# A masked attention layer on one core: its loads and stores placed anew in the steps of the schedule

## The chip, the cores and the metric

The kernel runs on one core of a Trainium2 chip. The core has five engines with a list of instructions each: PE (TensorE, matrix products), DVE (VectorE), ACT (ScalarE), POOL (GpSimd) and SP (SyncE), which here issues every load and store of the attention. The engines wait for each other by semaphores. Sixteen DMA engines move the data. The metric is the time of one execution on the device in microseconds (us); smaller is better. Names of instructions and lines (L709 is line 709) are those of the kernel before, unless said otherwise.

## The reference, cut to what matters

```python
def layer(inputs, adj, Wq, bq, Wk, bk, Wv, bv, Wo, bo):   # inputs (16, 1024, 512), 8 heads of 64
    q = (inputs @ Wq + bq).reshape(bs, n, N_HEADS, HEAD_DIM)
    k = (inputs @ Wk + bk).reshape(bs, n, N_HEADS, HEAD_DIM)
    v = (inputs @ Wv + bv).reshape(bs, n, N_HEADS, HEAD_DIM)
    logits = jnp.einsum('bqhd,bkhd->bhqk', q, k) / np.sqrt(HEAD_DIM)
    logits = jnp.where((adj > 0)[:, None, :, :], logits, NEG_INF)
    attn = jax.nn.softmax(logits, axis=-1)
    out = jnp.einsum('bhqk,bkhd->bqhd', attn, v).reshape(bs, n, EMBED_DIM) @ Wo + bo
    return jax.nn.relu(out)
x = _layernorm(x + layer(x, adj, ...), axis=-1)
```

All is in float32; adj is 16 x 1024 x 1024 integers.

## The kernel before

The program has two parts. `project` makes q, k and v of all 16 batches and writes them to memory (the first 1100 us or so). `attend` is the rest, and the change is in it alone.

`attend` runs through 16 batches x 8 heads. One head of one batch is a *unit* of T = 4 *steps*; a batch has 32 steps, and there are 512 in all. In a step two tiles of 128 queries are taken against all 1024 keys: PE makes the scores (`scores`, L693, 12 matmuls), DVE adds the mask and takes the row extremum (L890, twice), ACT the exponential with the row sums (L778, twice), DVE transposes the probabilities (L900, twice). PE multiplies the transposed probabilities of the unit before with v (`mix`, L709) in three chunks, in the steps 0, 1 and 2 of a unit, 96, 96 and 64 of its passes each; ACT copies the result out (L793).

Beside that runs the output of the batch before, one tile of 128 rows per unit. In the order of the steps (for a tile whose slot is s, `out_slot`, L333, always the last step of a unit): ACT `split_high` L798 and POOL `split_low` L620 (s-1), PE `project_out` L722 and L725 (s), ACT `clip` L804 and POOL `add_x` L627, which adds the residual from `x_res` (s+1), ACT `total` L809 (s+2), POOL `centre` L632 and ACT `squares` L816 (s+3), POOL `finish` L638 to L643 (s+4), store L536 (s+6). POOL also makes one mask tile of the next batch per unit (`make_mask`, L598 and L600, step 0), the reciprocal of the row sums (`invert`, L606, step 3) and, once per pair of heads, `combine` (L613 and L616, step 1): it adds the halves and multiplies with `inv_b`, the reciprocals that DVE turned, SP wrote to memory (L514) and SP read back for all rows (L521).

Every engine has its own list, written out by hand: `rounds(slot)` calls that engine's `slot(b, par, t)` for each step, and the order of the calls in `slot` is the order of its instructions. Each helper begins with `until(...)`, a wait on a semaphore; the engine's later work stands behind that wait. `outs_of(b, t, shift)` gives the tiles whose slot plus shift is step t, `masks_of` the mask tiles likewise. SP's list is one row of DMA issues on one queue. Per unit it moves 3840 KB:

- q of the unit 2 x 256 KB, k 2 x 512 KB (`load_qk`, L491 and L494; the two halves e are the two query halves, k is loaded for each), into one of two buffers, after the scores of the unit that used the buffer (`scored`)
- v in three chunks of 384, 384 and 256 KB, four issues each (`load_v`, L503), each after the chunk of `mix` that used the room (`part_mixed`)
- the mask tile 512 KB (`load_adj`, L527), after POOL has read the one before (`edges_made`)
- the residual tile 256 KB (`load_x`, L531), after `squares` of the tile before (`ready`)
- the reciprocals: four small stores and 256 KB back (`store_inv`, `load_inv`)
- the output tile 256 KB (`store`, L536), after `finish` (`finished`)

Of the kernel before, what the change touches and what calls it, by code (L numbers as in the profile page):

```python
# [38 lines left out]
def one(b):  # L39
    return slice(b, b + 1) if isinstance(b, int) else bass.ds(b, 1)  # L40
# [267 lines left out]
def attend(nc, x, adj, wo, bo, qk_all, v_all, inv_all, out):  # L308
# [47 lines left out]
    def there(b, n, per):  # L356
        return not (b is FIRST and n < 0) and not (b is LAST and n >= per)

    with ExitStack() as ctx:
# [125 lines left out]
        def _(sp):  # L485
            def load_qk(b, u, e):

                h = u % HEADS
                rows, of = slice(e * HD, (e + 1) * HD), slice(h % 2 * HD, (h % 2 + 1) * HD)
                until(sp, scored, b, STEPS, (u - 1) * T)  # L490
                sp.dma_start(q_part[rows, u % 2, :, :].bitcast(F32),  # L491
                             qk_all[one(b + u // UNITS), h // 2, of, QH:QL + 1, e * T * P:(e + 1) * T * P]
                             .rearrange("o p w n -> p (o w) n")).then_inc(qk_in[u % 2], 16)
                sp.dma_start(k_part[rows, u % 2, :, :].bitcast(F32),  # L494
                             qk_all[one(b + u // UNITS), h // 2, of, KH:KL + 1, :].rearrange("o p w n -> p (o w) n")
                             ).then_inc(qk_in[u % 2], 16)
# [40 lines left out]

            for e in range(2):
                load_qk(FIRST, 0, e)
# [7 lines left out]
            for c in range(CHUNKS):  # L547
                load_v(FIRST, 0, c)
            for e in range(2):
                load_qk(FIRST, 1, e)  # L550

            def slot(b, par, t):
                u, e = (t + 6) // T, (t + 6) % T
                if e < 2 and there(b, u, UNITS) and not (b is FIRST and u < 2):
                    load_qk(b, u, e)
                u, c = (t - 1) // T, (t - 1) % T
                if c < CHUNKS and 0 <= u < UNITS and not (b == FIRST and u == 0):
                    load_v(b, u, c)
                u = (t - 5) // T
                if (t - 5) % T == 0 and there(b, u, UNITS):  # L560
                    store_inv(b, u)
                u = (t - 6) // T
                if (t - 6) % T == 0 and there(b, u, UNITS):
                    load_inv(b, u)
                for n in masks_of(b, t, -2):
                    load_adj(b, n)
                for o in outs_of(b, t, -1):
                    load_x(b, o)
                for o in outs_of(b, t, 6):
                    store(b, o)  # L570
# [422 lines left out]
```

## Time and profile before

| | before |
|---|---|
| median of 3 runs | 3625.85 us (3624.95 to 3638.51) |
| the profiled execution | 3625.79 us |
| its span in the trace | 3623.7 us |
| mean granted clock of TensorE | 0.986 |
| busy in the span: PE, DVE, ACT, POOL | 3339.9, 2740.3, 2067.6, 1286.2 us |
| DMA | 716.59 MB, mean 198 GB/s |

The span is one execution on the chip; 2.1 us lie around it. The busy times are sums over both parts of the program. They say little by themselves, as in `project` PE is the busy one and in `attend` another; the rows below are taken from `attend`.

### The profile page before, as it was taken

To read this page: it belongs to the slowest core of one execution; us is meant where nothing else is said; L and a number is where in the kernel's file an instruction comes from. 1 tells how busy PE (TensorE), PEld (TensorE's weight loads), DVE (VectorE), ACT (ScalarE), POOL (GpSimd) and SP (SyncE) were. 2 spreads that over 40 slices of the span, in tenths; PEclk is the share of its full clock that TensorE was granted. 3 is DMA by queue.
4 is the path that set the end of the run, shared out by engine and by line. 5 is a ranking of instruction groups with operands and counts; after the bars stand their busy time and mean duration, and the time that the engine had idled before them with its cause. 6 is when DMAs were issued, how large, how long until landed. Compare 5 with 4: busy or idle time off the path is not lost.

```text
span 3623.7 us, 108205 instructions
## 1 busy us (share of the span) xinstructions
PE 3339.9 (92%) x45184; PEld 2451.2 (68%) x45184; DVE 2740.3 (76%) x3663; ACT 2067.6 (57%) x3588; POOL 1286.2 (35%) x1255
## 2 busy tenths in 40 slices
PE   8999999999994789899999999999999998999998
PEld 6888888888883566666666666666666666666666
DVE  3333333333326999999999999999999999999996
ACT  2221221222223667777777777777777777777775
POOL 0000000000001245555555555555555555555445
PEclk9999999999997999999999999999999999999999
DMA  6655656656657778888888888888888888888884
GB/s 199 210 174 177 209 177 181 202 180 186 194 160 190 178 181 213 204 207 214 214 212 211 205 210 204 211 211 207 215 208 208 209 208 208 199 211 207 197 186 134
DMA packets 434509, 716.59 MB, mean 198 GB/s; under 512 B 194176, under 2 KB 194176, under 8 KB 417664
## 3 DMA queue, kind: packets, MB, share of 16 engines
q1 hardware_dynamic: 434048, 710.12, 75.7%
q8 instruction: 328, 5.37, 0.7%
q14 instruction: 133, 1.09, 0.1%
HBM read 508.04 MB, written 201.85 MB: 196 GB/s over the span
## 4 chain that ended last, share of the span: by engine, by line
PE 22%; DVE 19%; issue 8%; DMA 8%; POOL 6%; SPq 6%; ACT 2%; POOLq 0%; DVEq 0%; ACTq 0%
PE mixed L709 8%; PE score L693 8%; DMA x_res<-in_x_dram 7%; DVE prob_first L890 6%; DVE prob_t L900 6%; DVE prob_second L890 5%; PE mixed L725 5%; SPq L503 3%; POOL att L613 2%; POOL att L616 1%; POOL z L627 1%; ACT prob_first L778 1%; SPq L514 1%; POOL mask L600 1%; PE mixed L722 1%
## 5 line engine op out<-in xcount | busy, mean ns | idle before, releaser
L709 PE MATMUL mixed<-prob_t,v_block 32*64 32x256 f32 x32768 | 1027.5, 382 | 53.6 <-issue 52.5
L693 PE MATMUL score<-k_part,q_part 64*128 64x512 f32 x6144 | 864.1, 413 | 169.1 <-DVE neg_max L890 139.4
L709 PEld LDWEIGHTS mixed<-prob_t,v_block 32*64 32x64 f32 x32768 | 719.7, 132 | 325.8 <-issue 215.4
L693 PEld LDWEIGHTS score<-k_part,q_part 64*128 64x128 f32 x6144 | 555.5, 187 | 465.4 <-DVE neg_max L890 276.0
L778 ACT ACTIVATE prob_first<-prob_first,neg_max 128x1024 f32<-128x1024 f32 x512 | 587.2, 1147 | 450.3 <-DVE neg_max L890 448.5
L890 DVE CUSTOM_DVE_ANT_0 prob_first<-score,mask 128x1024 f32<-128x1024 f32 x512 | 609.6, 1191 | 71.4 <-PE score L693 58.8
L224 ACT ACTIVATE out_qk<-bank,bias_qk 128x512 fp32r<-128x512 f32 x256 | 175.8, 688 | 808.0 <-PE bank L184 797.1
L900 DVE STREAM_TRANSPOSE prob_t<-prob_first 128x1024 f32<-128x1024 f32 x512 | 618.2, 1207 | 23.4 <-ACT prob_first L778 23.1
L900 DVE STREAM_TRANSPOSE prob_t<-prob_second 128x1024 f32<-128x1024 f32 x512 | 635.0, 1240 | 0.0
L890 DVE CUSTOM_DVE_ANT_0 prob_second<-score,mask 128x1024 f32<-128x1024 f32 x512 | 624.5, 1220 | 0.0
L778 ACT ACTIVATE prob_second<-prob_second,neg_max 128x1024 f32<-128x1024 f32 x512 | 586.8, 1146 | 1.6
L272 DVE SCALAR_TENSOR_TENSOR out_qk<-bank,bias_qk,out_qk 128x512 fp32r<-128x512 f32 x256 | 191.6, 750 | 428.5 <-ACT out_qk L224 428.5
L627 POOL TENSOR_TENSOR z<-z,x_res 128x512 f32<-128x512 f32 x120 | 155.2, 1294 | 768.6 <-DMA x_res<-in_x_dram 693.6
L587 POOL MEMSET bias_pad<- 128x512 f32 x1 | 0.5, 524 | 1099.6 <-POOLq L54 1099.6
L184 PE MATMUL bank<-xt_hi,w_hi 128*128 128x512 f32 x1024 | 281.7, 397 | 17.3 <-DVE w_lo L288 17.3
L184 PE MATMUL bank<-xt_lo,w_hi 128*128 128x512 f32 x1024 | 281.3, 396 | 0.0
L184 PE MATMUL bank<-xt_hi,w_lo 128*128 128x512 f32 x1024 | 281.3, 396 | 0.0
L280 DVE TENSOR_TENSOR out_v<-bank,bias_v 128x512 f32<-128x512 f32 x128 | 88.5, 692 | 241.9 <-PE bank L184 237.3
L184 PEld LDWEIGHTS bank<-xt_hi,w_hi 128*128 128x128 f32 x1024 | 193.0, 189 | 64.1 <-issue 17.2
L620 POOL TENSOR_TENSOR att_lo<-att,att_hi 128x512 fp32r<-128x512 f32 x120 | 153.9, 1283 | 215.1 <-ACT att_hi L798 215.0
L606 POOL TENSOR_TENSOR row_inv<-row_sum,neg_one 128x8 f32<-128x8 f32 x128 | 212.5, 1660 | 37.0 <-ACT prob_second L778 37.0
L184 PEld LDWEIGHTS bank<-xt_hi,w_lo 128*128 128x128 f32 x1024 | 192.7, 188 | 47.0
(75 smaller groups left out, 3642.3 us busy)
## 6 DMA issues: line engine op xcount, KB each, us to landing
qk_all<-out_qk SPq DMA_DIRECT2D x256, 512.0 KB, 2.8
k_part<-qk_all SPq DMA_DIRECT2D x256, 512.0 KB, 7.5
v_block<-v_all SPq DMA_DIRECT2D x1024, 96.0 KB, 4.1
q_part<-qk_all SPq DMA_DIRECT2D x256, 256.0 KB, 5.7
adj_in<-in_adj_dram SPq DMA_DIRECT2D x120, 512.0 KB, 7.5
x_raw<-in_x_t_dram SPq DMA_DIRECT2D x32, 1024.0 KB, 7.6
v_all<-out_v SPq DMA_DIRECT2D x512, 64.0 KB, 1.7
v_block<-v_all SPq DMA_DIRECT2D x512, 64.0 KB, 8.1
```

What stands on the lines that cost most here:

```text
L184: last = nc.tensor.matmul(out, lhs, rhs, start=n == 0, stop=n == len(terms) - 1)
L224: nc.scalar.activation(out_qk[:, m % QK_RING, 0, :], bank[n % BANKS][:, :], ACT.Identity, bias=bias_qk[:, which, pair:pair + 1]).then_inc( ...
L272: nc.vector.scalar_tensor_tensor(out=out_qk[:, m % QK_RING, 1, :], in0=bank[n % BANKS][:, :], scalar=bias_qk[:, which, pair:pair + 1], in1 ...
L606: nc.gpsimd.tensor_tensor(row_inv[:, 0:QT], row_sum[:, u % 2, :], neg_one[:, :], ALU.pow).then_inc(inverted, 1)
L620: nc.gpsimd.tensor_tensor(att_lo[:, :, :], att_tile(par, o), att_hi[:, :, :].bitcast(F32), ALU.subtract).then_inc(att_lo_done, 1)
L627: nc.gpsimd.tensor_tensor(zo, zo, x_res[:, o % 2, :], ALU.add).then_inc(summed, 1)
L693: last = nc.tensor.matmul(score[e][:, cols], q_part[rows, u % 2, a, s * P:(s + 1) * P], k_part[rows, u % 2, c, cols], start=n == 0, stop=n ...
L709: last = nc.tensor.matmul(mixed[cols, i, 0:QT * BLK], v_block[rows, 2 * j + odd, :], prob_t[rows, u % 2, 2 * j + odd, :, :, :] .rearrange( ...
L725: last = nc.tensor.matmul(outp, parts[a][:, g, :], w[c][:, g, :], start=False, stop=n == len(terms) - 1)
L778: nc.scalar.activation(prob(t, e), prob(t, e), ACT.Exp, bias=neg_max[:, t % RING, e:e + 1], scale=-1.0, accum_out=row_sum[:, u % 2, n:n + ...
L890: nc.vector.tensor_tensor_reduce(out=prob(t, e), in0=score[e][:, :], in1=mask[:, par ^ (t // STEPS), t % T + T * e, :], scale=-SCALE / SHR ...
L900: nc.vector.transpose(prob_t[:, u % 2, :, e, t % T, :], prob(t, e).rearrange("p (j c) -> p j c", j=FJ)).then_inc(turned, 1)
```

## The change

It rewrites SP's list in `attend`. `load_qk` is split into `load_q`, which issues both halves of q at once, and `load_k`, whose half e waits for one and two more steps of `scored`. The order in a step's `slot` becomes: store, v, q or k, reciprocals out, reciprocals in, mask, x. In steps of the schedule, the second half of q goes out one step earlier than before, the halves of k one step later each, the mask tile one step earlier (shift -2 becomes -3), x two steps earlier (-1 becomes -3), the reciprocals' load one step later (t-6 becomes t-7). The store stands first in its step instead of last (shift 6 becomes 5: out of the end of one step into the head of another). The first mask load is issued ahead of the loop.

```diff
--- before.py
+++ after.py
@@ -483,14 +483,21 @@

         @block.sync
         def _(sp):
-            def load_qk(b, u, e):
+            def load_q(b, u):
+
+                h = u % HEADS
+                of = slice(h % 2 * HD, (h % 2 + 1) * HD)
+                until(sp, scored, b, STEPS, (u - 1) * T)
+                for e in range(2):
+                    sp.dma_start(q_part[e * HD:(e + 1) * HD, u % 2, :, :].bitcast(F32),
+                                 qk_all[one(b + u // UNITS), h // 2, of, QH:QL + 1, e * T * P:(e + 1) * T * P]
+                                 .rearrange("o p w n -> p (o w) n")).then_inc(qk_in[u % 2], 16)
+
+            def load_k(b, u, e):

                 h = u % HEADS
                 rows, of = slice(e * HD, (e + 1) * HD), slice(h % 2 * HD, (h % 2 + 1) * HD)
-                until(sp, scored, b, STEPS, (u - 1) * T)
-                sp.dma_start(q_part[rows, u % 2, :, :].bitcast(F32),
-                             qk_all[one(b + u // UNITS), h // 2, of, QH:QL + 1, e * T * P:(e + 1) * T * P]
-                             .rearrange("o p w n -> p (o w) n")).then_inc(qk_in[u % 2], 16)
+                until(sp, scored, b, STEPS, (u - 1) * T + 1 + e)
                 sp.dma_start(k_part[rows, u % 2, :, :].bitcast(F32),
                              qk_all[one(b + u // UNITS), h // 2, of, KH:KL + 1, :].rearrange("o p w n -> p (o w) n")
                              ).then_inc(qk_in[u % 2], 16)
@@ -535,8 +542,9 @@
                 m = (b * QT + o) % Z_RING
                 sp.dma_start(rows_of(out, b + o // QT, o % QT), z[:, m, :]).then_inc(z_free[m], 16)

+            load_q(FIRST, 0)
             for e in range(2):
-                load_qk(FIRST, 0, e)
+                load_k(FIRST, 0, e)
             for t in range(T):
                 for n in (t, t + T):
                     sp.dma_start(adj_first[:, n * N:(n + 1) * N], rows_of(adj, FIRST, n)).then_inc(first_in, 16)
@@ -546,28 +554,33 @@
                 sp.wait_ge(first_in, (t + 1) * 32)
             for c in range(CHUNKS):
                 load_v(FIRST, 0, c)
+            load_q(FIRST, 1)
             for e in range(2):
-                load_qk(FIRST, 1, e)
+                load_k(FIRST, 1, e)
+            load_adj(FIRST, 0)

             def slot(b, par, t):
-                u, e = (t + 6) // T, (t + 6) % T
-                if e < 2 and there(b, u, UNITS) and not (b is FIRST and u < 2):
-                    load_qk(b, u, e)
+                for o in outs_of(b, t, 5):
+                    store(b, o)
                 u, c = (t - 1) // T, (t - 1) % T
                 if c < CHUNKS and 0 <= u < UNITS and not (b == FIRST and u == 0):
                     load_v(b, u, c)
+                u, part = (t + 6) // T, (t + 6) % T
+                if part < 3 and there(b, u, UNITS) and not (b is FIRST and u < 2):
+                    if part == 0:
+                        load_q(b, u)
+                    else:
+                        load_k(b, u, part - 1)
                 u = (t - 5) // T
                 if (t - 5) % T == 0 and there(b, u, UNITS):
                     store_inv(b, u)
-                u = (t - 6) // T
-                if (t - 6) % T == 0 and there(b, u, UNITS):
+                u = (t - 7) // T
+                if (t - 7) % T == 0 and there(b, u, UNITS):
                     load_inv(b, u)
-                for n in masks_of(b, t, -2):
+                for n in masks_of(b, t, -3):
                     load_adj(b, n)
-                for o in outs_of(b, t, -1):
+                for o in outs_of(b, t, -3):
                     load_x(b, o)
-                for o in outs_of(b, t, 6):
-                    store(b, o)
                 if b == LAST and t == STEPS - 1:
                     sp.wait_ge(masked, BATCH * TILES)
                     for o in range(QT):
```

The other engines keep their order. One unit of SP's list in the middle of the program, before (out_dram is the store, qk_all and v_all the q, k and v in memory; what an issue waits for stands in brackets):

```order
L536 DMA out_dram<-z 128x512 [waits finished]
L491 DMA q_part<-qk_all 64x2x512 [waits scored]
L494 DMA k_part<-qk_all 64x2048
L503 DMA v_block<-v_all 32x768 [waits part_mixed]
L503 DMA v_block<-v_all 32x768 x3
L521 DMA inv_b<-inv_all 64x1024 [waits att_kept,inv_out]
L527 DMA adj_in<-in_adj_dram 128x1024 [waits edges_made]
L531 DMA x_res<-in_x_dram 128x512 [waits ready]
L491 DMA q_part<-qk_all 64x2x512 [waits scored]
L494 DMA k_part<-qk_all 64x2048
L503 DMA v_block<-v_all 32x512 [waits part_mixed]
L503 DMA v_block<-v_all 32x512 x3
```

After, from the mask load on:

```order
L534 DMA adj_in<-in_adj_dram 128x1024 [waits edges_made]
L510 DMA v_block<-v_all 32x768 [waits part_mixed]
L510 DMA v_block<-v_all 32x768 x3
L492 DMA q_part<-qk_all 64x2x512 [waits scored]
L492 DMA q_part<-qk_all 64x2x512
L510 DMA v_block<-v_all 32x512 [waits part_mixed]
L510 DMA v_block<-v_all 32x512 x3
L501 DMA k_part<-qk_all 64x2048 [waits scored]
L528 DMA inv_b<-inv_all 64x1024 [waits att_kept,inv_out]
L543 DMA out_dram<-z 128x512 [waits finished]
L501 DMA k_part<-qk_all 64x2048 [waits scored]
L538 DMA x_res<-in_x_dram 128x512 [waits ready]
```

The two q loads stand together now, the k loads apart from them and from each other, and the store stands ahead of the second k load and of x. In KB before, by the steps 1, 2, 3, 0 of a unit: 384 and the store's 256; 256 + 512 + 384 + 256 + 512 + 256; 256 + 512 + 256; none. After: 384 + 512; 384 + 512; 256 + 512 + 256; 256 + 512 + 256.

The start of SP's list, from the loads of the second unit on, before:

```order
L491 DMA q_part<-qk_all 64x2x512
L494 DMA k_part<-qk_all 64x2048
L491 DMA q_part<-qk_all 64x2x512
L494 DMA k_part<-qk_all 64x2048
L527 DMA adj_in<-in_adj_dram 128x1024
L491 DMA q_part<-qk_all 64x2x512 [waits scored]
L494 DMA k_part<-qk_all 64x2048
L527 DMA adj_in<-in_adj_dram 128x1024 [waits edges_made]
```

After:

```order
L492 DMA q_part<-qk_all 64x2x512 x2
L501 DMA k_part<-qk_all 64x2048 [waits scored] x2
L534 DMA adj_in<-in_adj_dram 128x1024
L534 DMA adj_in<-in_adj_dram 128x1024 [waits edges_made]
L492 DMA q_part<-qk_all 64x2x512 [waits scored]
L492 DMA q_part<-qk_all 64x2x512
L501 DMA k_part<-qk_all 64x2048 [waits scored] x2
```

The k loads of the second unit wait for the first scores now, and the first mask load stands behind them.

## Rows read from the trace of the kernel before

**Rows 1.** Windows: us, then each engine's busy us and instructions; clock; DMA share; GB/s.

```profile
1180.00:3560.00 2380.00, 2176.87 (x39431) 1521.62 (x39428) 2293.60 (x3119) 1769.58 (x3199) 1238.67 (x1187) 0.99 0.85 205
2000.00:2500.00 500.00, 460.24 (x8292) 321.29 (x8300) 478.40 (x653) 373.86 (x679) 268.47 (x262) 0.99 0.86 207
```

**Rows 2.** Totals of waits, 1200 to 3550: us in total, times, longest us.

```profile
POOL z L627 <- DMA x_res<-in_x_dram: 684.5, 102, 10.5
...
ACT x_res L816 <- POOL z_mean L632: 87.9, 41, 3.6
...
PE mixed L709 <- issue: 52.0, 48, 2.5
DVE prob_first L890 <- PE score L693: 50.2, 48, 3.5
ACT z L809 <- POOL z L627: 47.2, 45, 3.3
...
ACT att_hi L798 <- POOL att L616: 35.2, 13, 4.0
...
PE mixed L722 <- ACT att_odd L793: 28.4, 27, 3.1
...
DVE prob_t L900 <- ACT prob_first L778: 23.1, 22, 2.8
```

**Rows 3.** Timeline of PE: start, us, work, count, idle time before.

```profile
2342.15 1.66 PE L693 MATMUL score<-k_part,q_part 64*128 64x512 f32 x12
2343.74 1.54 PE L709 MATMUL mixed<-prob_t,v_block 32*64 32x256 f32 x46
2346.82 1.94 PE L709 MATMUL mixed<-prob_t,v_block 32*64 32x256 f32 x50 [1.54 <-issue]
```

**Rows 4.** DMA queues, 2340 to 2349: packets, MB, share of 16 engines.

```profile
q8 instruction: 1, 0.02, 0.9%
```

**Rows 5.** DMA queues, 2344.2 to 2345.6, columns as above.

```profile
q8 instruction: 1, 0.02, 5.6%
```

**Rows 6.** DMA, 2000 to 2500: a queue; issues (count, KB each, median us to landing).

```profile
q8 instruction: 65, 1.06, 1.0%
...
x_res<-in_x_dram SPq DMA_DIRECT2D x26, 256.0 KB, 8.0
```

**Rows 7.** Timeline of all engines, 3145 to 3164.

```profile
3145.24 1.27 POOL L627 TENSOR_TENSOR z<-z,x_res 128x512 f32<-128x512 f32 x1 [9.51 <-DMA x_res<-in_x_dram]
...
3153.49 0.63 ACT L798 ACTIVATE att_hi<-att 128x512 fp32r<-128x512 f32 x1 [3.96 <-POOL att L616]
...
3155.99 1.25 DVE L900 STREAM_TRANSPOSE prob_t<-prob_first 128x1024 f32<-128x1024 f32 x1 [2.74 <-ACT prob_first L778]
...
3163.22 1.23 DVE L890 CUSTOM_DVE_ANT_0 prob_first<-score,mask 128x1024 f32<-128x1024 f32 x1 [1.29 <-PE score L693]
```

**Rows 8.** Timeline of all engines, 2399 to 2418.

```profile
2399.61 1.70 SPq L503 DMA_DIRECT2D v_block<-v_all  x4
...
2401.04 2.85 PE L709 MATMUL mixed<-prob_t,v_block 32*64 32x256 f32 x96
...
2403.41 0.36 SPq L536 DMA_DIRECT2D out_dram<-z  x1
...
2405.13 3.02 SPq L503 DMA_DIRECT2D v_block<-v_all  x4
...
2405.58 1.98 PE L709 MATMUL mixed<-prob_t,v_block 32*64 32x256 f32 x64
...
2409.39 0.43 SPq L531 DMA_DIRECT2D x_res<-in_x_dram  x1
...
2409.68 0.77 POOL L643 TENSOR_SCALAR z<-z,z_mean,inv_std 128x512 f32<-128x512 f32 x1
...
2411.18 6.94 SPq L503 DMA_DIRECT2D v_block<-v_all  x5
...
2414.86 2.85 PE L709 MATMUL mixed<-prob_t,v_block 32*64 32x256 f32 x96
```

## Prediction

> **What bounds the kernel now.** I read the busy table by windows first, then the totals of waits, then two short timelines, then the DMA queues of the same moments. The sum is made against the profiled execution's 3625.8 us (span 3623.7); the median of the three runs, 3625.85, is the same number. The measurement tells a change from none at about 0.5%, 18 us.
>
> The change touches the attention only. In its 2380 us (1180 to 3560) DVE is busy 2293.6 us, so DVE is the bound and only 86.4 us can be won without making DVE's own work shorter [rows 1]. The DMA engines have a share of 0.85 at 205 GB/s there [rows 1], which is high, but no row of the waits names a large wait of PE for a load. Of DVE's 86.4 us the totals of waits name the two large parts: 50.2 us in 48 waits of its first mask-and-max for the scores of PE, and 23.1 us in 22 waits of its transpose for ACT's exponential [rows 2]. Where each begins is what the change must be weighed by.
>
> *PE's late scores.* PE itself waits 52.0 us in 48 pieces ahead of a matmul of `mix` for nothing that the profile names ("issue") [rows 2]; the count and the sum are those of DVE's wait, so I take them for the same events, about 1.05 us each. One of them: in the second chunk PE runs 46 matmuls, stands 1.54 us, and goes on with 50 [rows 3]. In the queue of instructions one packet moves in 2340 to 2349 [rows 4], and it moves between 2344.2 and 2345.6 [rows 5]; PE goes on at 2346.82. So PE waits for its next instructions. A packet is 1.06 MB / 65 = 16.3 KB, and 16584 PE instructions (matmuls and weight loads of 2000 to 2500) over 65 packets are 255 [rows 1, 6]. Between two such stops PE thus runs about 128 matmuls. Counted back from the stop that is 46 of this chunk, 12 of the scores before it [rows 3] and 70 of the 96 of the first chunk, which ended at 2342.15; 96 take 2.85 us [rows 8], 70 then 2.1, so the block began about 2340.1. The packet came some 4 us after that, in a stretch in which the DMA engines are 0.86 busy with data [rows 1, 5]. My reading, which no row proves, is that the request goes out when the block before begins and that its packet then stands behind the data that the queue holds.
>
> *The x chain.* POOL stands 684.5 us in 102 waits for `x_res` [rows 2]: the load is issued in the step before its use and lands 8.0 us later [rows 6]. POOL is not the bound, but one queue of work hangs on it. In 3145 to 3157 it reads: `add_x` after 9.51 us of wait for x; then mask, the pair's `combine`; `split_high` on ACT 3.96 us late for it; the exponential behind that; DVE's transpose 2.74 us late [rows 7]. PE's output projection is held by the same ACT copies (28.4 us in 27 pieces in all [rows 2]), and the next scores reach DVE 1.29 us late [rows 7].
>
> **The change part by part.** Only SP's list is written anew; PE, DVE, ACT and POOL keep their order. Per unit it moves the same 3840 KB as before, with the same number of issues. No arithmetic is added.
>
> *x two steps earlier.* Before, x went out at 2409.39 and, with 8.0 us to landing, was there near 2417.4 [rows 6, 8], when POOL had long stood for it. After, it is the last issue of the step whose first is the store: near 2411.9, and wanted four steps later (18.6 us, 2380 / 128 units), near 2433 to 2436, about 20 us ahead; with the same 8.0 us to landing it lies there 12 us early. The 684.5 us of POOL's wait go (what comes last for `add_x` is then ACT's clip), and with it what hangs on it: at least DVE's 23.1 us, at most those and PE's 28.4 us, 51.5 together [rows 2]. Both rows are in part the same events (the one in [rows 7] shows both), so I take the 23.1 and a quarter of the other: **-30 us**. The 87.9, 47.2 and 35.2 us of ACT's waits [rows 2] are the links of this chain, not more of it.
>
> *Keys, reciprocals and masks a step later or earlier.* The second half of the keys goes out at the head of the unit's last stretch, two steps (9.3 us, 2 x 2380 / 512) ahead of its scores, and a load beside it takes 8.0 us to land (x, [rows 6]): nothing if the queue is then nearly empty, up to 1 us a unit if not. The reciprocals are wanted two steps later by `combine`, POOL being idle ahead of it: nothing. The mask load goes before the chunk's v and waits for a POOL step that the x chain no longer delays: nothing.
>
> *The burst.* This is the part that can cost. In either version all but one chunk of v (384 KB) of a unit's bytes, 3456 KB or 3.54 MB, are issued between about 2403.4 and 2412 to 2413 [rows 8], and nothing in the rest of the unit. At 207 GB/s and a share of 0.86 [rows 1] the full engines move 0.241 MB a us, so the burst takes 14.7 us and is drained near 2418.1, in both. What counts for PE's instruction packets is when it is drained, since the stops fall into the dense stretch of `mix` that begins at 2414.86 at the earliest in this unit, with the last of the burst ahead of them. So the placing into equal steps does not take the stops away: before, nothing was issued in one step of four, and that step gets its megabyte from the others, but the queue's content at the end of the burst stays.
>
> What does change is how much lies in the queue in the middle. Before, q and k stood ahead of the second v chunk, and 256 + 256 + 512 KB (the store, q and k) went in at once. After, the order is mask 512, v 384, q 512, then v 256 behind the wait for the third chunk (PE ends it at 2405.58 + 1.98 = 2407.56 [rows 8]), then k 512. At 2407.56 there are 1408 KB = 1.44 MB in and 4.16 x 0.241 = 1.00 out: 1.8 us of work left. The four issues of v take 1.70 us in one place and 3.02 in the other [rows 8]. At their mean, 2.4, k goes out near 2410.0, with 1.70 MB in and 1.59 out: 0.4 us left. With 3.02 in both places (the one 1.3 us later moves all behind it) k goes out at 2411.3, and the queue has been dry for 0.9 us. So the dry time lies between 0 and 0.9 us a unit; I take the middle, 0.45, since both durations stand in the same unit. The end of the burst, and each packet that waits for it, is later by that: 48 x 0.45 = **+22 us** (bounds 0 and +43).
>
> A rule of the Trainium skill bears on this: the page "DMA: Bandwidth & Descriptors", section "Queues, rings and completion order", says that a DMA engine takes turns between the queues it has work for, packet by packet. By it an instruction packet waits for one packet of data and never for the queue, and the term of +22 would be 0. The packet that came 4 us into its block [rows 3, 5] speaks against it, but no row shows when it was asked for.
>
> *Sum.* 3625.8 - 30 + 22 = **3618 us**. At the start the second unit's k now waits for the first scores; that is once, a few us at most, and I count nothing. The tail keeps its order and time.
>
> **The rivals.**
>
> *The packets don't care for the data.* Then the stops stay as they are (52.0 us) and the x chain alone goes: 3626 - 30 = 3596, or 3574 if all of the 51.5 goes. For it: DVE's waits for ACT are plain links in a chain that the change cuts, and the placing of the burst leaves its end alone. The rule cited above gives this case too. Against it: the late packet of [rows 5], and stops that fall only where the queue is full. 0.27.
>
> *The stops vanish.* If the level of the queue at the dense stretch falls enough for the packets to come in time, DVE's 50.2 us go as well [rows 2]: 3626 - 30 - 50 = 3546. Against it: the same 3.54 MB end at the same 2418. 0.07.
>
> *The store stops SP (slower).* The store of the output is now the first of its step and waits for POOL's `finish`, which ends at 2409.68 + 0.77 = 2410.45 [rows 8], while SP gets there between 2410.4 and 2411.9; the 512 KB of the second keys and x stand behind it. With that wait, or the third chunk's gate a little later, the queue runs dry 1.3 us a unit, and the 22 becomes 62, with some ten new stops of 1 us in units that had none: 3626 - 30 + 62 + 10 = 3668. It decides, that is ends above 3644, from (30 + 18) / 48 = 1.0 us dry a unit, just above my bound of 0.9. For it: SP has no slack at that place, and POOL is shown late in many units. Against: POOL gets earlier once x is there. 0.26.
>
> **How the numbers follow.** The forecast (chain gone, burst somewhat later) has 0.40 and lies within 0.5%. The two faster cases hold 0.27 + 0.07 = 0.34, the slower one 0.26. The range of 3580 to 3660 goes down to where the chain gives 46 of its 51.5 us with no loss, and up to where the queue is dry 1.1 us a unit with the ten new stops (-30 + 53 + 10 = +33); it leaves out the vanishing stops and about half of the slower case, 0.2 in all. The forecast's own range is 3608 to 3639: from a dry time that costs 12 us, below which the case would be the first rival, up to its bound of 43.
>
> **What would show it.** Right: POOL's wait of 684.5 us for `x_res` is gone, its `add_x` waits for ACT's clip; ACT's waits of 87.9, 47.2 and 35.2 us and DVE's 23.1 us for ACT are small; PE's "issue" wait in `mix` stays at 52 us or more, near 70, and DVE's 50.2 us for PE goes with it. Wrong in the burst: that wait falls under 45 us (the second rival) or stays at 52 with a time near 3596 (the first). Wrong on the store: SP's store waits long, keys land late, PE or DVE shows a wait for `k_part`. Wrong in the chain: DVE's wait for ACT stays near 23 us though x lands early.

## The result: faster by 1.4%, at the low end of the range

The changed kernel takes 3581.74 us (median of 4 runs, 3576.85 to 3588.44) against 3625.4 for the kernel before: ratio 0.9863, 95% interval 0.9834 to 0.9892. The forecast was 3618 us, no change that can be told, within 3580 to 3660. The profiled execution took 3576.85 us (span 3574.7), 49 us under that of before.

The busy time by windows, changed kernel, columns as in [rows 1]:

```profile
1180.00:3560.00 2380.00, 2211.14 (x40085) 1548.52 (x40082) 2318.34 (x3160) 1788.43 (x3244) 1270.88 (x1219) 1.00 0.80 208
2000.00:2500.00 500.00, 466.17 (x8443) 326.41 (x8441) 489.67 (x668) 381.02 (x694) 274.15 (x266) 1.00 0.82 213
```

In the same 500 us of the attention DVE is busy 489.7 us, before 478.4 [rows 1]. The DMA engines move more (213 GB/s against 207) in less of their time (0.82 against 0.86): 0.260 MB per us of busy time, where the prediction used 0.241 for both. The totals of waits, 1200 to 3550 (us, times, longest):

```profile
POOL z L640 <- ACT z L817: 489.5, 120, 7.2
...
PE mixed L722 <- issue: 44.7, 58, 1.9
DVE prob_first L903 <- PE score L706: 32.4, 46, 1.7
...
DVE prob_first L903 <- issue: 5.3, 7, 1.8
...
PE mixed L735 <- ACT att_odd L806: 2.6, 2, 1.6
...
ACT x_res L829 <- POOL z_mean L645: 0.4, 1, 0.4
```

Against [rows 2]: POOL's wait for x is gone and it waits for ACT's clip, as foretold; ACT's waits of 87.9, 47.2 and 35.2 us and DVE's 23.1 us for ACT are gone or under 1 us; PE waits 2.6 us for ACT's copies instead of 28.4. PE's stops for instructions ("issue" ahead of `mix`, now L722) were foretold to grow towards 70 us; they fell from 52.0 to 44.7, in 58 pieces instead of 48, and DVE's wait for PE from 50.2 to 32.4. That these are waits for instructions, the two traces bear out beyond the one example of the prediction: every stop of either kernel stands at a multiple of 256 in the count of PE's instructions, or one beside it. SP's list for one unit of the changed kernel (start, us, issue):

```profile
2410.79 1.72 SPq L510 DMA_DIRECT2D v_block<-v_all  x4
2412.61 1.28 SPq L521 DMA_DIRECT2D inv_all<-inv_t  x4
2413.94 0.36 SPq L534 DMA_DIRECT2D adj_in<-in_adj_dram  x1
2415.16 1.71 SPq L510 DMA_DIRECT2D v_block<-v_all  x4
2416.91 2.68 SPq L492 DMA_DIRECT2D q_part<-qk_all  x2
2419.63 1.98 SPq L510 DMA_DIRECT2D v_block<-v_all  x4
2421.66 0.49 SPq L501 DMA_DIRECT2D k_part<-qk_all  x1
2422.25 0.54 SPq L528 DMA_DIRECT2D inv_b<-inv_all  x1
2422.84 0.59 SPq L543 DMA_DIRECT2D out_dram<-z  x1
2423.47 0.47 SPq L501 DMA_DIRECT2D k_part<-qk_all  x1
2423.98 0.60 SPq L538 DMA_DIRECT2D x_res<-in_x_dram  x1
```

Two things are to be seen. The store (2422.84) holds nothing up. And the mask load (2413.94) is the only large issue ahead of the second chunk of v, which waits for PE and goes out at 2415.16; in the kernel before the store stood there, at 2403.41, and q and k after it, ahead of the chunk at 2405.13 [rows 8].

### The profile page after: what moved, and what is told of

Same layout as the page of the kernel before. It is cut to its first block, busy times and chain, and to the rows that moved or that the text cites. A ratio compares the mean times of both kernels' runs of the same rounds, so it can differ in the third digit from the quotient of the medians.

```text
span 3574.7 us, 108205 instructions
## 1 busy us (share of the span) xinstructions
PE 3329.3 (93%) x45184; PEld 2441.1 (68%) x45184; DVE 2736.4 (77%) x3663; ACT 2061.2 (58%) x3588; POOL 1291.3 (36%) x1255
## 4 chain that ended last, share of the span: by engine, by line
DVE 30%; PE 28%; issue 9%; DMA 1%; POOL 0%; SPq 0%; ACT 0%; DVEq 0%; POOLq 0%
PE score L706 11%; PE mixed L722 11%; DVE prob_t L913 11%; DVE prob_first L903 10%; DVE prob_second L903 9%; PE mixed L738 5%; PE mixed L735 1%; DMA prob_t<-in_adj_dram 1%; DVE neg_max L903 0%; DMA k_part<-qk_all 0%; PE score L766 0%; POOL prob_second L691 0%; DVE inv_t L921 0%; SPq L510 0%; POOL inv_std L689 0%
## 5 line engine op out<-in xcount | busy, mean ns | idle before, releaser
L722 PE MATMUL mixed<-prob_t,v_block 32*64 32x256 f32 x32768 | 1026.2, 381 | 45.9 <-issue 44.9
L722 PEld LDWEIGHTS mixed<-prob_t,v_block 32*64 32x64 f32 x32768 | 717.2, 131 | 321.2 <-issue 218.0
L184 PEld LDWEIGHTS bank<-xt_lo,w_hi 128*128 128x128 f32 x1024 | 192.5, 188 | 47.2
```

The source lines that it names most:

```text
L184: last = nc.tensor.matmul(out, lhs, rhs, start=n == 0, stop=n == len(terms) - 1)
L722: last = nc.tensor.matmul(mixed[cols, i, 0:QT * BLK], v_block[rows, 2 * j + odd, :], prob_t[rows, u % 2, 2 * j + odd, :, :, :] .rearrange( ...
```

## The experiments

The theory to test was that of the prediction, in three parts: PE's packets of instructions wait behind the data in the DMA queue; the x chain costs 30 us by itself; the placing of the rest costs some 20. The rival: the x chain is the whole gain. A summary first. "Stops" is PE's idle time ahead of the v matmuls put down to "issue", "DVE idle" that ahead of its first mask-and-max and of its first transpose, both over the whole span of the profiled execution (the groups by line).

| run | ratio to before (95%) | profiled, us | stops, us | DVE idle, us |
|---|---|---|---|---|
| before | 1 | 3625.8 | 52.5 | 94.8 |
| after | 0.9863 (0.9834 to 0.9892) | 3576.9 | 44.9 | 48.0 |
| e1_x_early | 1.0003 (0.9976 to 1.0029) | 3633.8 | 74.0 | 104.2 |
| e2_x_late | 0.9829 (0.9796 to 0.9862) | 3573.2 | 35.1 | 46.5 |
| e3_v_first | 1.0042 (1.0021 to 1.0062) | 3638.4 | 60.6 | 104.7 |
| e4_less_k | 0.9779 (0.9745 to 0.9814) | 3537.2 | 6.1 | 14.6 |
| f1_store_back | 0.9869 (0.9827 to 0.9911) | 3591.8 | 44.9 | 63.8 |
| f2_mask_back | 1.0147 (1.0098 to 1.0197) | 3687.0 | 98.8 | 150.3 |
| f3_qk_back | 0.9894 (0.9849 to 0.9939) | 3572.7 | 40.8 | 46.5 |
| f4_x_store_moved | 0.9812 (0.9769 to 0.9855) | 3557.3 | 24.3 | 29.2 |
| g1_mask_early | 0.9959 (0.9933 to 0.9985) | 3631.6 | 59.8 | 100.7 |
| g2_before_less_k | 0.9909 (0.9883 to 0.9934) | 3586.3 | 13.5 | 58.8 |
| g3_mask_x_early | 0.9899 (0.9849 to 0.9950) | 3605.1 | 53.6 | 78.9 |
| h1_x_store_first | 0.9855 (0.9814 to 0.9895) | 3572.6 | 38.0 | 45.6 |
| j1_bytes_for_mask | 0.9995 (0.9971 to 1.0019) | 3655.5 | 86.9 | 124.0 |
| j2_x_one_later | 0.9789 (0.9739 to 0.9840) | 3558.4 | 23.5 | 32.6 |
| j3_x_store_qk | 0.9865 (0.9809 to 0.9920) | 3581.9 | 37.6 | 55.8 |
| l1_q_ahead | 0.9899 (0.9867 to 0.9930) | 3593.0 | 56.9 | 62.6 |
| l2_after_same_chip | 0.9857 (0.9802 to 0.9911) | 3582.3 | 47.1 | 55.9 |
| l3_x_one_later_same_chip | 0.9835 (0.9782 to 0.9888) | 3553.1 | 20.9 | 28.2 |

The profiled time less DVE's idle time is 3523 to 3537 us in all of them: what a placement does to the time shows in these two gaps of DVE. Some kernels spread by up to 1% over their runs, and the profiled one can stand at either end (f1's and j1's are their slowest, e4's and l3's their fastest), so ratios decide, and the rows show where.

**x alone (e1_x_early).** One edit in the kernel before:

```diff
-                for o in outs_of(b, t, -1):
+                for o in outs_of(b, t, -3):
                     load_x(b, o)
```

> The kernel before with one edit: x is loaded two steps earlier (shift -3), all else as it was. If the x chain is worth the 30 us of the prediction, about 3595 us, with DVE's wait for ACT (23.1 us) and POOL's wait for x (684.5 us) gone and PE's wait for instructions in the chunks of v near its 52 us. If the whole gain of the change is the x chain, about 3581 us, and DVE's wait for PE falls from 50.2 us to about 32 with it. If the chain is worth only DVE's waits for ACT, about 3602 us.

Nothing was gained: 1.0003. The chain is gone (no wait of POOL for x, none of DVE for ACT), but the stops grew by as much. Waits, 1200 to 3500:

```profile
POOL mask L598 <- DMA adj_in<-in_adj_dram: 176.7, 88, 11.9
...
DVE prob_first L890 <- PE score L693: 76.2, 67, 4.0
PE mixed L709 <- issue: 72.4, 61, 2.6
```

PE's 52.0 us of stops are 72.4 now, and DVE's 50.2 for PE are 76.2, about the 50.2 + 23.1 of [rows 2] together. POOL waits longer for the mask too, but no wait of DVE names it. Both the 30 us of the prediction, as a net gain, and the rival (the x chain is the whole gain) fall.

Where the time went can be read by laying the two profiled executions side by side, unit by unit (a unit counted from DVE's second mask-and-max in its last step to the next). The 22 units in which DVE waited for ACT took 26.4 us less in e1. The 22 units right after them took 13.4 us more: they had 3.6 us of stops in the kernel before and have 14.0 now. The 66 units with no such wait in them or beside them took 11.2 us more (stops 37.4 to 44.1), but so large a difference may be one between two executions: the first eight units, in which no x is loaded yet, differ by 8.9 us. So the chain's price is real, and half of it comes back one unit later, where the chain's delay had kept the stops away; the other half is not placed.

**x late in the changed kernel (e2_x_late).** All else as changed:

```diff
-                for o in outs_of(b, t, -3):
+                for o in outs_of(b, t, -1):
                     load_x(b, o)
```

> The changed kernel with x loaded in the step before its use again (shift -1), all else as changed. If the placing of the rest costs the 22 us of the prediction, about 3647 us. If it is neutral, about 3625 us, the time before. If it gains (PE's stops shorter, since the end of the burst drains faster), 3610 to 3618 us. x now is issued in another place of the list, so POOL's wait for x may be shorter than the 684.5 us of before.

0.9829, below the changed kernel and below everything expected. So the placing of the rest is no cost of 22 us but the whole gain, the end of the chain included: x is little of a problem there even when loaded late (104.9 us of POOL's waits in 24 pieces, none of DVE for ACT).

**v ahead of q and k in the kernel before (e3_v_first).** In `slot` the two pieces change places:

```diff
-                if e < 2 and ...: load_qk(b, u, e)
                 if c < CHUNKS and ...: load_v(b, u, c)
+                if e < 2 and ...: load_qk(b, u, e)
```

> The kernel before with one edit: within a step SP issues the chunk of v ahead of q and k, so that the last data of a unit's burst are k (512 KB, 64 partitions) and no longer the third chunk of v (256 KB, 32 partitions each issue). Same bytes, same x. If the kind of load that stands last sets how fast the burst drains (about 200 KB a us with v last, 285 in the changed kernel), PE's waits for instructions shorten by a quarter and the time is 3605 to 3615 us. If only the bytes count, 3625 us, within 5.

Slower, 1.0042, stops 60.6: what stands last in the burst was not it. What this edit also did is put q and k behind the wait of the v chunk, which costs in l1's pair of runs below.

**Fewer bytes (e4_less_k, g2_before_less_k).** The second load of k takes the high word alone (after the first batch), in the changed kernel and in the kernel before:

```diff
+                last = KL if b is FIRST or e == 0 else KH
-   ... qk_all[..., of, KH:KL + 1, :]
+   ... qk_all[..., of, KH:last + 1, :]
```

> The changed kernel with the second load of k cut to its high word: 256 KB less per unit in the burst (the low word of that half is left stale from the first batch, so this leaves out part of what the scores need). If PE's instruction packets wait behind the data in the queue, 256 KB at 285 KB a us are 0.9 us less ahead of each packet, the 44.9 us of PE's waits fall under 15, DVE's wait for PE with it, and the time is 3550 to 3560 us. If the packets do not care for the data, the waits stay at 45 us and the time at 3582 us, within 5.

> The kernel before with the second load of each k cut to its high word: 256 KB less per unit (the low word of that half is left stale from the first batch, so part of what the scores need is left out). x keeps its step. If PE's stops follow the data still in the queue, they go here as in the changed kernel with the same cut (6 us of waits for instructions): what is left over 3544 us is then the price of the x chain by itself, 10 to 30 us, so 3555 to 3575 us. If x lands early enough by the shorter queue, the chain goes too and the time is about 3545 us. If the stops do not depend on the queue, above 3600 us.

The stops go in both. Waits of the first, then of the second:

```profile
PE mixed L723 <- issue: 6.1, 9, 1.9
...
DVE prob_first L904 <- PE score L707: 4.2, 10, 0.6
```

```profile
POOL z L628 <- DMA x_res<-in_x_dram: 627.2, 98, 10.1
...
DVE prob_t L901 <- ACT prob_first L779: 31.9, 30, 2.8
...
DVE prob_first L891 <- PE score L694: 14.5, 22, 3.3
PE mixed L710 <- issue: 13.3, 20, 2.3
```

256 KB less of 3840 take 44.9 us of stops to 6.1 in one layout, 52.5 to 13.5 in the other. So PE's packets come later the more data there is to load. That they stand behind all of it is not so. In the trace of before one packet goes to PE per block of 256 of its instructions; between 1500 and 3300 us the next packet begins 1.3 us (median of 56) after PE has begun a block if the loads issued by then need 0.5 to 2 us more to land, and 3.7 us (median of 46) if they need 6 to 8. The second run shows the x chain by itself: with the stops nearly gone, it leaves DVE 31.9 us of waits for ACT, and the kernel is at 0.9909, where the changed order with the same bytes is at 0.9779. With stops and chain the ratio is 1, with stops alone (e1) 1.0003, with the chain alone 0.9909: the two are not simply added.

**Which part (f1, f2, f3: one part of the change undone).** In the changed kernel the store goes back to the end of its old step (f1); the mask goes back by a step, the first load with it (f2); q and k go back into pairs (f3).

```diff
f1:
-                for o in outs_of(b, t, 5):        (first in slot)
+                for o in outs_of(b, t, 6):        (last in slot)
                     store(b, o)
f2:
-            load_adj(FIRST, 0)
-                for n in masks_of(b, t, -3):
+                for n in masks_of(b, t, -2):
                     load_adj(b, n)
f3:
-                    if part == 0: load_q(b, u)
-                    else: load_k(b, u, part - 1)
+                if e < 2 and ...: load_qk(b, u, e)
```

> The changed kernel with the store back at the end of its old step (shift 6, after the mask load), so that it no longer stands at the head of the burst's last step. If PE's stops follow the time that the data still need when a packet of instructions is asked for, the burst's end has 256 KB less: 1.0 us off each stop, PE's 44.7 us of waits for instructions near 20, and about 3560 us. If the store's place is not what counts, 3582 us, within 6. If the store at the head held SP back (the slower rival of the prediction), it falls below 3560 as k goes out earlier.

> The changed kernel with the mask load of 512 KB one step later again (shift -2, where before had it), all else as changed. If the gain of the change comes from these 512 KB going out ahead of the burst instead of within it, the backlog at PE's requests is up to 2 us longer, the waits for instructions are above 70 us and the time is 3620 us or more. If the mask's place is free, 3582 us, within 6. In between if only the part of it counts that the thin queue of the steps before leaves undone.

> The changed kernel with q and k loaded in pairs again, in the steps in which the kernel before loads them (v still first in its step; the store, the mask, x and the reciprocals as changed). The k of 512 KB then goes out a step earlier and no longer stands in the burst's last step. If the late k is what keeps the burst long, PE's waits for instructions fall under 30 us and the time to about 3560. If loading k early brings the backlog of before back, the waits rise to 60 or more and the time to about 3610. If it is free, 3582, within 6.

The store is free (0.9869) and so is the pairing of q and k (0.9894), as far as the intervals tell. f1's third theory, that the store held SP back, falls; so does my first for it: 256 KB moved to another place did not shorten the stops. The mask is the part that counts: put back, 1.0147, slower than before, near the time of the slower rival, with 98.8 us of stops. SP in one unit of that run:

```profile
2410.49 0.72 SPq L538 DMA_DIRECT2D x_res<-in_x_dram  x1
2415.48 1.73 SPq L510 DMA_DIRECT2D v_block<-v_all  x4
2417.31 1.29 SPq L521 DMA_DIRECT2D inv_all<-inv_t  x4
2422.39 1.71 SPq L510 DMA_DIRECT2D v_block<-v_all  x4
2424.14 1.29 SPq L492 DMA_DIRECT2D q_part<-qk_all  x2
2425.47 0.59 SPq L534 DMA_DIRECT2D adj_in<-in_adj_dram  x1
```

PE in the same stretch, the chunk that this v chunk waits for:

```profile
2416.91 1.55 PE L721 MATMUL mixed<-prob_t,v_block 32*64 32x256 f32 x48
...
2420.65 1.69 PE L721 MATMUL mixed<-prob_t,v_block 32*64 32x256 f32 x48 [2.19 <-issue]
```

And the busy share of the DMA engines in 40 slices of that unit (2414.5 to 2433, in tenths; GB/s below):

```profile
DMA  9999998999986201000688725969898997799999
GB/s 275 323 390 359 217 204 184 208 204 237 228 208 155 64 13 35 0 0 0 159 213 246 199 51 151 292 190 252 195 244 306 372 399 204 191 292 314 244 190 133
```

The same of the changed kernel's unit above (2410.8 to 2429.1):

```profile
DMA  4979999837899679457527797594879997999999
GB/s 94 251 150 222 287 219 189 198 79 166 260 385 378 220 249 345 85 98 262 166 34 161 233 345 161 175 260 72 197 251 295 215 206 184 273 336 439 327 219 201
```

With the mask put back SP issues nothing between 2418.6 and 2422.39, since the next item is the v chunk and PE, stopped for 2.19 us, ends that chunk at 2422.3. The queue runs empty (slices of 0 GB/s), all the rest of the unit goes out later, and its data are still being moved when PE asks for its next instructions. My reading is a ring: a stop delays the wait of the v chunk, that wait empties the queue, and the late burst makes the next stop longer. In the changed kernel the mask's 512 KB bridge that wait. Over 1400 to 3400 us at most one of the sixteen engines is at work for 1.5 us a unit in the 4 us around the second chunk's issue in the kernel with the mask put back, and for 0.9 us in the changed kernel. That parts no cause from its effect, since a stop of PE makes this wait longer too.

**The square (g1_mask_early, g3_mask_x_early).** In the kernel before the mask goes to `-3` (g1), and mask and x both do (g3).

```diff
+            load_adj(FIRST, 0)
-                for n in masks_of(b, t, -2):
+                for n in masks_of(b, t, -3):
                     load_adj(b, n)
g3 besides:
-                for o in outs_of(b, t, -1):
+                for o in outs_of(b, t, -3):
                     load_x(b, o)
```

> The kernel before with one edit: the mask load goes out one step earlier (shift -3, the first one ahead of the loop), all else as before. The changed kernel with the mask put back ran at 3680 us, so the mask's step is worth about 98 us there. If it works by taking 512 KB out of the stretch in which q, k, v and x are issued, then here too PE's waits for instructions fall from 52 us to under 25, x lands earlier since the mask no longer stands ahead of it (POOL's 684.5 us under 200), and the time is 3550 to 3570 us, at or below the changed kernel's. If the mask's step only matters together with the other edits, 3600 to 3625 us.

> The kernel before with two edits: the mask load one step earlier (-3) and x two steps earlier (-3); q, k, the reciprocals and the store stay. With the mask alone, x alone and none of both this makes a square. x alone gave nothing (ratio 1.0003), since PE's stops took the place of the chain. If the stops are gone with the mask's 512 KB out of the burst, x early may win what is left of the chain: 3550 us or less. If x, issued behind the last loads of a unit, adds its 256 KB ahead of the packets of instructions, as it did in the changed kernel (3582 against 3567), it is slower than the mask alone by 10 to 15 us.

0.9959 and 0.9899, both far from the gains expected. In the kernel before, the store, q and k stand ahead of the wait already, which would leave the mask nothing to bridge: it is worth 0.4% there and 2.8% (0.9863 against 1.0147) in the changed order. x, worth nothing alone, is worth 0.6% when the mask is early (the intervals overlap).

**Which bytes, and is it the wait of the v chunk (j1, l1).** j1: the changed kernel with the mask put back, and the store (shift 6, first) and x (`-2`) in the step it left. l1: the mask put back, and only q ahead of v:

```diff
j1 and l1:
-            load_adj(FIRST, 0)
-                for n in masks_of(b, t, -3):
+                for n in masks_of(b, t, -2):
j1 besides:
-                for o in outs_of(b, t, 5): store(b, o)
+                for o in outs_of(b, t, 6): store(b, o)
-                for o in outs_of(b, t, -3): load_x(b, o)
+                for o in outs_of(b, t, -2): load_x(b, o)
l1 besides:
+                if part == 0 and ...: load_q(b, u)
                 if c < CHUNKS and ...: load_v(b, u, c)
-                if part < 3 and ...: load_q or load_k
+                if 0 < part < 3 and ...: load_k(b, u, part - 1)
```

> The changed kernel with the mask put back by a step (which alone made it 3680 us) and, in its place, the store and x moved into the step that the mask left (store shift 6, first in it; x shift -2, last in it): 512 KB out of it, 512 KB into it. If what costs in that run is that the DMA queue lies empty in that step, so that the rest ends later, the same number of other bytes mends it: PE's waits for instructions back from 93.6 us to under 45, 3560 to 3590 us. If it is the mask's own place that counts (POOL waiting for it, or its 512 KB among q and v), the time stays above 3640 us.

> The changed kernel with the mask put back by a step (3680 us by itself), and in the next step the two loads of q issued ahead of the v chunk, so ahead of that chunk's wait for PE. No load changes its step; 512 KB only pass in front of a wait. If the run with the mask put back is slow because nothing stands ahead of that wait and the DMA queue runs empty meanwhile, this mends it: PE's waits for instructions from 93.6 us to under 50 and the time to 3580 to 3610 us. If the mask's step counts for another reason, it stays above 3650 us.

j1 mends about half (1.0147 to 0.9995, of 0.9863), and its stops stay at 86.9 us. It put less in front of the second chunk than was meant: the store, first in its step, went out ahead of the first chunk's wait, at the end of the burst (2436.14 us, that chunk at 2441.51), so that x's 256 KB alone stand between the two chunks. l1 mends most: 0.9899, stops 56.9 instead of 98.8, with no load in another step. So it is shown that the order at this wait costs: 512 KB passed in front of it take back 2.5% of the 2.8%. That it works through the empty queue is the reading that fits, and j1's half fits it; no run parts it from the 512 KB less that then go out behind the wait. SP's list with l1's order, the same view:

```profile
2425.96 1.29 SPq L521 DMA_DIRECT2D inv_all<-inv_t  x4
2427.29 1.29 SPq L492 DMA_DIRECT2D q_part<-qk_all  x2
2428.62 1.98 SPq L510 DMA_DIRECT2D v_block<-v_all  x4
```

**A better version (f4, h1, j2, j3, l2, l3).** All are the changed kernel with: store at shift 6 and x at `-2` (f4); the same two at the head of the step, ahead of v (h1); x at `-2` alone (j2); f4 with q and k in pairs (j3). l2 is the changed kernel and l3 is j2 again, on one chip.

```diff
j2, l3, and f4 with the store:
-                for o in outs_of(b, t, -3):
+                for o in outs_of(b, t, -2):
                     load_x(b, o)
f4:
-                for o in outs_of(b, t, 5):
+                for o in outs_of(b, t, 6):
                     store(b, o)
h1: both as in f4, x moved up behind the store, ahead of load_v
j3: both as in f4, and load_qk as in f3
```

> The changed kernel with two loads of 256 KB taken out of the burst's last step: x goes out two steps before its use in place of three (the step of the first v chunk and the mask), the store one step later, first in that step. The burst's last step then holds the second k alone. If PE's stops follow the data still to be moved when its packet is asked for, 512 KB less are 1.9 us, PE's waits for instructions are under 12 us, as they were with 256 KB of k left out, DVE's wait for PE is under 8, and the time is about 3545 us. If the bytes in the step before are only delayed into the burst's end, 3575 us or more.

> The changed kernel with the store and x at the head of the step of the first v chunk (store shift 6, x shift -2), ahead of that chunk's wait for PE. In the run that put both into that step (x last) the queue lay empty for some 2 us before that chunk's issue, while 22 us of PE's waits for instructions were left. Putting 512 KB into the empty stretch takes up to 1 us off the end of the next burst: PE's waits under 10 us and 3545 us. If SP is held at its head by the store's wait for POOL, the chunk and the mask go out later and nothing is won: 3556 us or more.

> The changed kernel with x alone one step later (shift -2, in the step of the mask, last there); the store stays where the change put it. With x and the store both moved it ran at 3556 us, with x two steps later at 3567. If x's 256 KB at the end of the burst are what the stops wait for, about 3560 us and PE's waits for instructions near 25 us. If the store's move was the one that counted, 3580 us.

> The run with x and the store in the mask's step (3556 us), with q and k in pairs as before the change besides, so that no load is left in the unit's last step and SP issues all of it a step earlier. If the stops follow the end of the burst, and the end follows the last issue, PE's waits for instructions fall from 22.2 us to under 12 and the time is about 3547 us. If the queue is never empty in that stretch, so that the end is set by the bytes alone, no change: 3556 us, within 6.

> The changed kernel itself, beside the two others, for a comparison on one chip: 0.985 to 0.989 of the kernel before, PE's waits for instructions near 43 us.

> The changed kernel with x one step later (shift -2), as once before (ratio 0.9789 on another chip): if the 256 KB at the end of the burst are what the stops wait for, 20 to 28 us under the changed kernel on this chip too, and under the kernel before by 2%; if the earlier figure came from the chip, less than 10 us under the changed kernel.

f4 and j2 agree, at 0.9812 and 0.9789: x's step counts; the store's adds nothing that can be told. On one chip the changed kernel ran at 0.9857 (3574.41 to 3584.39) and j2 at 0.9835 (3553.09 to 3575.24), 13 us by the medians, between the two expectations; its runs lie lower with one small overlap. The waits of j2 on the other chip:

```profile
PE mixed L722 <- issue: 21.1, 26, 1.9
DVE prob_first L903 <- PE score L706: 20.6, 25, 3.3
```

The stops are half of the changed kernel's, in j2 and in l3. x one step later, which takes its 256 KB off the end of the burst and puts them in the mask's step, is with f4 the best complete version found, though neither can be told from e2. h1 (0.9855) and j3 (0.9865) missed: each was to shorten the burst further, and the stops rose to 38.0 and 37.6. In h1 x went out ahead of the first chunk's wait, and between the two chunks stands the mask alone, as in the changed kernel, whose time it has. Why j3 and f1, with 768 KB there, are no faster than the changed kernel isn't settled: bytes ahead of a wait are not the whole account.

## Why the prediction was wrong

The direction of the sum was right and its size was not: -8 us foretold, -44 measured. That the time still lies just inside the range is luck: its low end stood for a chain worth 46 us with nothing won or lost by the rest, and the rest is what brought the gain (e2).

*What bounds the kernel* held. (PE's instructions in its window are 8292 + 8300 = 16592 [rows 1], not 16584: 255 a packet either way.) DVE's idle time accounts for the time of every run within 14 us. The reading of PE's stops as waits for instructions that come later the more data is queued holds too: with less data they nearly go (e4, g2). That a packet stands behind all the queued data does not hold (3.7 us of wait where the data need 6 to 8). The rule cited from the Trainium skill, "DMA: Bandwidth & Descriptors", section "Queues, rings and completion order", would leave the stops as they were when only the amount of data changes. 44.9 us became 6.1, so here the measurement decides against that use of it. The first rival, whose times of 3596 or 3574 lie nearest to the result, is out by its condition. The prediction's own sign for the second rival, stops under 45 us, is met by a hair (44.7), and its time of 3546 is not.

*"at least DVE's 23.1 us, at most those and PE's 28.4 us"* for the x chain failed. The waits went as foretold, and the units in which they stood are 26.4 us shorter in e1; but by itself x early is worth 0 (1.0003), below the lower bound. What a delay costs was taken as DVE's wait under its name, and what its end does to the stops was put at nothing: 13.4 us came back in the units right after.

*"The mask load ... nothing"* failed most: the mask's step is worth 2.8% in the changed kernel (f2). The prediction had seen that the queue's level falls while SP waits for a v chunk, but looked at the third chunk only; at the second the changed order puts q and k behind the wait, and without the mask nothing is left ahead of it.

*"the burst takes 14.7 us and is drained near 2418.1, in both"* and its +22 failed. PE's stops fell instead of growing. The sum took one rate, 0.241 MB a us; the changed kernel moves 0.260 (213 GB/s at 0.82), by which 3.54 MB take 13.6 us and not 14.7, a gain of 1.1 us where 0.45 was charged. Why it moves more per busy time is open: the kernels with the changed order move 0.246 to 0.265 and those with the old order 0.234 to 0.246 (GB/s by share, 2000 to 2500). Of its parts, the store put back alone gives 0.246 (f1), the pairs of q and k 0.251 (f3), the mask 0.254 (f2), x 0.261 (e2). The rate is not the time, though: f1 moves less per busy us and runs as fast.

*The slower rival* had the right effect, a queue run dry, and the wrong place: not the store (f1: free) but the second v chunk's wait. That its 3668 us is near the change without the mask (3680) is a coincidence.

## What to carry to other kernels

Two delays are not simply added: one that goes can bring out another, and not only in the same step. Cut one in thought and ask what the other then costs, or take away each alone on the chip and compare unit by unit. In a hand-made list of loads, look at each issue that waits for another engine and count what has been issued ahead of it; a load moved in front of such a wait can be worth more than its step says, and one moved behind it may empty the queue. A long unrolled stretch of short matmuls as this one gets its instructions through the same DMA engines as the data [rows 5, 6]: less data in the queue when it asks was worth time here even though no data arrived late.

## What the runs showed of the hardware that was not expected

PE's supply of instructions is no small matter when the queue is full: stops of 52.5 us in the kernel before, 44.9 in the changed one, 98.8 there with the mask put back, 6.1 there with 256 KB less per unit. The Trainium skill, "Runtime: NRT & Kernel Launch", section "Instruction fetch mechanics", calls the cost of passing from one block of 256 instructions to the next "mostly hidden"; the 255 instructions per packet agree [rows 1, 6], and so does the count, since 48 stops stand against some 308 blocks in the attention of the kernel before [rows 1, 2]. DVE, the bound, has as many waits for PE. The DMA engines moved between 0.234 and 0.265 MB per us of their busy time with the order of the same loads alone.
